# A graph layer in fp32 on four workers: the column sums of chunks of four tiles by 256 columns move from GpSimd to VectorE

## The chip, the cores and the metric

One Trainium2 chip, 8 cores. The odd cores (1, 3, 5, 7) work, each on 2048 of the 8192 rows of the result; the even ones only keep a ScalarE loop running. The metric is the device time in microseconds (us) of the slowest core.

## The reference

```python
def reference(x, adj, W, b):            # x 8192x256, adj 8192x8192, W 256x256, b 256, all fp32
    h = jnp.maximum(_layernorm(x), 0.0)
    deg = adj.sum(axis=1)
    dis = (deg + 1e-8) ** (-0.5)
    a_norm = dis[:, None] * adj * dis[None, :]
    return x + (a_norm @ h) @ W.T + b
```

## The kernel before

Every worker needs the degrees (row sums of `adj`) of all 8192 nodes. For the 48 tiles of 128 nodes that belong to others it loads the whole rows (`rows`, pairs of pieces of 1368 columns), and ScalarE and VectorE each sum one piece of a pair; the next load into a ring slot waits for both sums. Its own rows of `adj` come transposed, as chunks (`turned`) of two tiles by 512 columns or four tiles by 256 columns, 1024 elements a partition, into 36 slots `at` (and now and then into half of `at_sum`). TensorE multiplies each tile with the scaled, normed `x` of its nodes; GpSimd adds each tile into `at_sum`, and what stands there at the end of a part is turned and folded by VectorE into the degrees of the own tiles, in six parts of 4, 4, 2, 2, 2 and 2 tiles. Only then are the `x` tiles of that part scaled, and their products can run. All queues are in order and their order is fixed by steps in the `*_ORDER` lists; a slot is loaded anew once its products and its adds are done. Chunks of four tiles occur in the last four parts alone, 16 of them: 5, 5, 3 and 3.

Of the kernel before, what the change touches and what calls it, by code (L numbers as in the profile page):

```python
# [8 lines left out]
ALU = mybir.AluOpType  # L9
ACT = mybir.ActivationFunctionType  # L10
AX_X = mybir.AxisListType.X
# [9 lines left out]
T = 128  # L21
# [5 lines left out]
BANK = 512  # L27
# [52 lines left out]
LATE = 4  # L80
LATE_FROM = OTHERS - LATE
PARTS = ((0, 4), (4, 4), (8, 2), (10, 2), (12, 2), (14, 2))
# [5 lines left out]
def part_of(m):  # L88
    return max(e for e, (first, _) in enumerate(PARTS) if first <= m)
# [3 lines left out]
CHUNKS = []  # L93
# [40 lines left out]
for _c in range(1, len(CHUNKS)):  # L134
    if _c - 1 not in JOINED and CHUNKS[_c][0] - CHUNKS[_c - 1][0] < JOIN_WITHIN:
        JOINED.add(_c)
ADDED = [0]
for _chunk in CHUNKS:
    ADDED.append(ADDED[-1] + _chunk[3])


def in_part(c, e):
    _, _, _, _, first, count = CHUNKS[c]
    return first < PARTS[e][0] + PARTS[e][1] and PARTS[e][0] < first + count


PART_LAST = [max(c for c in range(len(CHUNKS)) if in_part(c, e)) for e in range(len(PARTS))]
PART_STEP = [CHUNKS[c][0] for c in PART_LAST]

TURN_LAG = (1.1, 0.3, 0.3, 0.2, 0.2, 0.8)  # L150
POWER_LAG, SCALE_LAG, PRODUCT_LAG = 0.1, 0.2, 0.3
TURN_STEP = [step + lag for step, lag in zip(PART_STEP, TURN_LAG)]

# [45 lines left out]
def in_slots(last, first_in_sum_slot):  # L199
# [30 lines left out]
AT_SLOT = _slots[:len(CHUNKS)]  # L230
# [42 lines left out]
    + [(EVICT_STEP[i], 4, "evict", a) for i, a in enumerate(FINAL_QUARTERS)])  # L273
DVE_ORDER = sorted(
    [(LOAD_STEP[q], 0, "sum", q) for q, load in enumerate(LOADS) if load[3] == "dve"]
    + [(n + 1, 1, "degree", n) for n in range(OTHERS)]
    + [(STATS_STEP[i], 2, "stats", i) for i in range(GROUPS)]
    + [(NORM_STEP[n], 3, "norm", n) for n in range(OTHERS)]
# [2 lines left out]
    + [(TURN_STEP[e], 6, "own_degrees", e) for e in range(len(PARTS))]  # L281
    + [(EVICT_STEP[i], 7, "evict", a) for i, a in enumerate(FINAL_QUARTERS)])
POOL_ORDER = sorted(
    [(CHUNKS[c][0], 0, "add", c) for c in range(len(CHUNKS))]
    + [(n + 1, 1, "power", n) for n in range(OTHERS)]
    + [(STATS_STEP[i], 2, "power_var", i) for i in range(1, GROUPS)]
    + [(OWN_STATS_STEP[b], 3, "power_own_var", b) for b in range(QUARTERS)]
# [7 lines left out]
def build_program():  # L295
    nc = bass.Bass("TRN2", target_bir_lowering=False)
# [9 lines left out]
    with ExitStack() as ctx:  # L306
        def sb(name, shape):
            return ctx.enter_context(nc.sbuf_tensor(name, shape, F32))

        def sem(name):  # L310
            return ctx.enter_context(nc.semaphore(name))
# [3 lines left out]
        at_sum = sb("at_sum", [T, OWN])  # L315
# [12 lines left out]
        own_vare = sb("own_vare", [T, QUARTERS, QUARTER_TILES])  # L328
        own_rstd = sb("own_rstd", [T, OWN_TILES])
        blocks = sb("blocks", [T, BANK])  # L330
        warm = sb("warm", [T, 1])
        folded = sb("folded", [T, BANK // QUADRANT])
        parts = sb("parts", [T, OWN_TILES, QUADRANTS + 1])
# [7 lines left out]
        def slot(at_slot):  # L341
            return at[:, at_slot[0], :] if at_slot[0] != SUM_SLOT else at_sum[:, 0:2 * BANK]
# [42 lines left out]
        hd_ready = sem("hd_ready")  # L385
        hd_own_ready = sem("hd_own_ready")
        chunk_added = sem("chunk_added")
        blocks_turned = sem("blocks_turned")
        quadrants_folded = sem("quadrants_folded")
        parts_taken = sem("parts_taken")  # L390
# [6 lines left out]
        late_done = sem("late_done")  # L397
# [36 lines left out]
        def wait_for_chunk(engine, c):  # L434
            engine.wait_ge(chunk_loaded[AT_SLOT[LEADER[c]][0]], 16 * LOADED_USE[c])

        def wait_for_slot(engine, at_slot):

            before = at_slot[2]
            if before is not None:  # L440
                engine.wait_ge(products_done, LAST_OF_CHUNK[before] + 1)
                engine.wait_ge(chunk_added, ADDED[before + 1])
            elif at_slot[0] == SUM_SLOT:
                engine.wait_ge(blocks_turned, HALF_PARTS)

# [223 lines left out]
        def _(dve):  # L669
            def sum_rows(q):  # L670
                if q in SUMS_BEGIN:
                    dve.wait_ge(dege_ready, SUMS_BEGIN[q])
                if q < END_FROM:
                    dve.wait_ge(row_loaded[ROW_SLOT[q // 2][0]], 16 * ROW_SLOT[q // 2][2])
                else:
                    dve.wait_ge(end_loaded[(q - END_FROM) // 2], 16)
                nc.vector.tensor_reduce(row_sum(q), row_piece(q), AX_X, ALU.add).then_inc(dve_summed, 1)  # L677

            def degree(n):
                dve.wait_ge(act_summed, SUMS_END[n]["act"])  # L680
                dve.wait_ge(dve_summed, SUMS_END[n]["dve"])
                nc.vector.tensor_reduce(dis[:, n:n + 1], sums[:, n % SUM_SLOTS, 0:MOST_SUMS + 1], AX_X, ALU.add  # L682
                                        ).then_inc(dege_ready, 1)

            def group_stats(g):
                dve.wait_ge(x_loaded[g % GROUP_SLOTS], 16 * (g // GROUP_SLOTS + 1))
                if g:
                    dve.wait_ge(mv_done, g * GROUP)
                for j in range(GROUP):
                    nc.vector.bn_stats(stats[:, j, :], xs[:, g % GROUP_SLOTS, j, :]).then_inc(stats_done, 1)  # L690
                for j in range(GROUP):
                    dve.wait_ge(stats_done, g * GROUP + j + 1)
                    nc.vector.bn_aggr(mv[:, g % 2, j, :], stats[:, j, :]).then_inc(mv_done, 1)
                dve.wait_ge(mv_done, (g + 1) * GROUP)
                if g:
                    dve.wait_ge(rstd_ready, g)
                nc.vector.tensor_scalar(vare[:, :], mv[:, g % 2, :, 1], LN_EPS, None, ALU.add).then_inc(vare_ready, 1)  # L697

            def norm(n):
                i, j = x_place(n)  # L700
                dve.wait_ge(rstd_ready, i + 1)
                nc.vector.tensor_scalar(hd(n), hd(n), mv[:, i % 2, j, 0:1], rstd[:, i % 2, j:j + 1],  # L702
                                        ALU.subtract, ALU.mult).then_inc(x_normed, 1)
# [15 lines left out]
            def own_norm(m):  # L719
                dve.wait_ge(own_rstd_ready, m // QUARTER_TILES + 1)  # L720
                nc.vector.tensor_scalar(own_hd(m), own_hd(m), own_mv[:, m, 0:1], own_rstd[:, m:m + 1],  # L721
                                        ALU.subtract, ALU.mult).then_inc(own_normed, 1)

            def own_degrees(e):


                first, count = PARTS[e]
                dve.wait_ge(chunk_added, ADDED[PART_LAST[e] + 1])
                if e == 0:
                    dve.wait_ge(late_done, LATE)  # L730
                    dve.wait_ge(fills_ready, FILLS)
                if e:
                    dve.wait_ge(quadrants_folded, e)
                nc.vector.transpose(blocks[:, 0:T * count], at_sum[:, T * first:T * (first + count)]).then_inc(blocks_turned, 1)  # L734
                dve.wait_ge(blocks_turned, e + 1)
                if e:
                    dve.wait_ge(parts_taken, e * QUADRANTS * QUADRANTS)
                nc.vector.tensor_reduce(folded[:, 0:QUADRANTS * count],  # L738
                                        blocks[:, 0:T * count].rearrange("p (b k) -> p b k", k=QUADRANT), AX_X, ALU.add
                                        ).then_inc(quadrants_folded, 1)  # L740
                dve.wait_ge(quadrants_folded, e + 1)
                for to in range(QUADRANTS):
                    for of in range(QUADRANTS):
                        nc.vector.tensor_copy(  # L744
                            parts[to * QUADRANT:(to + 1) * QUADRANT, first:first + count, of],
                            folded[of * QUADRANT:(of + 1) * QUADRANT, 0:QUADRANTS * count].rearrange(
                                "p (m q) -> p m q", q=QUADRANTS)[:, :, to],
                        ).then_inc(parts_taken, 1)
                dve.wait_ge(parts_taken, (e + 1) * QUADRANTS * QUADRANTS)
                nc.vector.tensor_reduce(dege_own[:, first:first + count], parts[:, first:first + count], AX_X, ALU.add  # L750
                                        ).then_inc(dege_own_ready, 1)
# [10 lines left out]
            for _, _, what, i in DVE_ORDER:  # L762
                if what == "sum":
                    sum_rows(i)
                elif what == "degree":
                    degree(i)
                elif what == "stats":
                    group_stats(i)
                elif what == "norm":
                    norm(i)  # L770
                elif what == "own_stats":
                    quarter_stats(i)
                elif what == "own_norm":
                    own_norm(i)
                elif what == "own_degrees":
                    own_degrees(i)
                else:
                    evict(i)
# [12 lines left out]
        def _(pool):  # L791
            def add_chunk(c):
# [3 lines left out]
                for j in range(tiles):  # L796
                    pool.wait_ge(chunk_added, ADDED[c] + j)
                    nc.gpsimd.tensor_tensor(columns, columns, chunk_tile(c, j), ALU.add).then_inc(chunk_added, 1)  # L798
# [107 lines left out]
```

## Time and profile before

| | |
|---|---|
| median of 3 runs | 693.87 us (693.61 to 694.84) |
| the profiled execution | 694.49 us, span of its slowest core (core 1) 693.1 us |
| the other workers' spans | 690.4, 689.8, 689.2 us |
| busy | PE 75%, POOL 57%, DVE 52%, ACT 35% |
| granted TensorE clock, core 1 | 0.884 on average |
| moved | 282.10 MB, mean 407 GB/s |

```profile
PE   0758658555525598876876684899699989999997
DVE  3755554433543274453533744755376655654655
POOL 2633633778998944456666686539887665100005
DMA  7999999999999999999999999999999999999996
GB/s 291 427 421 427 424 424 424 421 421 422 420 420 418 424 386 415 421 422 417 426 423 423 421 409 420 366 411 419 422 378 410 407 422 380 381 416 423 425 415 239
```

A digit is the busy share of one of 40 equal slices (17.3 us each) in tenths; GB/s is what the DMA engines moved in it. POOL is GpSimd, DVE is VectorE, ACT is ScalarE, PE is TensorE, SPq is the sequencer that issues the loads.

### The profile page before, as it was taken

The page shows a single profiled execution, that of the slowest core. Times are in us where ns is not written, and L with a number is a line of the kernel's source. Part 1 is how long each engine was busy: PE and PEld are TensorE (multiplying, and loading weights), DVE is VectorE, ACT ScalarE, POOL GpSimd, SP SyncE. Part 2 cuts the span into 40 slices and gives each one's busy share as a digit, 9 for nine tenths or more (in the row PEclk, how much of TensorE's full clock was granted, in tenths as well). Part 3 has the DMA queues.
Part 4 walks back from the last instruction along what each step waited for, and adds up shares of the span by engine and source line. Part 5 has one row for each costly group of instructions (what it writes and reads, how often), then busy time and mean ns, then how long its engine had stood idle before and what let it go on. Part 6 is the DMA issues. An engine that isn't in the chain of part 4 may idle for free.

```text
span 693.1 us, 6436 instructions; the slowest of 8 cores (666.3 to 693.1 us)
## 1 busy us (share of the span) xinstructions
PE 522.3 (75%) x1272; PEld 260.1 (38%) x1272; DVE 357.8 (52%) x548; ACT 241.6 (35%) x370; POOL 392.3 (57%) x385
## 2 busy tenths in 40 slices
PE   0758658555525598876876684899699989999997
PEld 0423223222212243332332232344235546566886
DVE  3755554433543274453533744755376655654655
ACT  1434333222223153333332333332143334444551
POOL 2633633778998944456666686539887665100005
PEclk9999889887866699987788898899989999999999
DMA  7999999999999999999999999999999999999996
GB/s 291 427 421 427 424 424 424 421 421 422 420 420 418 424 386 415 421 422 417 426 423 423 421 409 420 366 411 419 422 378 410 407 422 380 381 416 423 425 415 239
DMA packets 41223, 282.10 MB, mean 407 GB/s; under 512 B 4576, under 2 KB 4704, under 8 KB 18912
## 3 DMA queue, kind: packets, MB, share of 16 engines
q1 hardware_dynamic: 38304, 276.45, 96.2%
q10 hardware_dynamic: 2880, 5.24, 2.1%
q8 instruction: 11, 0.18, 0.1%
q14 instruction: 28, 0.23, 0.1%
HBM read 279.58 MB, written 2.10 MB: 406 GB/s over the span
## 4 chain that ended last, share of the span: by engine, by line
DMA 69%; DVE 12%; PE 6%; POOL 6%; issue 3%; SPq 1%; ACT 1%; POOLq 1%; DVEq 0%; ACTq 0%
DMA row_sb<-rows 55%; DVE sums L677 8%; DMA at<-rows 6%; PE acc L543 6%; DMA at<-turned 6%; POOL at_sum L798 5%; DMA at<-x_own 3%; DVE parts L744 3%; POOL at L804 1%; POOLq L854 0%; ACT row_sb L613 0%; SPq L482 0%; DVE blocks L734 0%; DVE folded L738 0%; POOL dis_own L825 0%
## 5 line engine op out<-in xcount | busy, mean ns | idle before, releaser
L543 PE MATMUL acc<-at,xs 128*128 128x512 f32 (+1 forms) x752 | 364.2, 645 | 146.0 <-ACT xs L619 146.0
L798 POOL TENSOR_TENSOR at_sum<-at_sum,at 128x512 f32<-128x512 f32 (+1 forms) x282 | 324.6, 1151 | 136.3 <-DMA at<-turned 104.9
L677 DVE TENSOR_REDUCE sums<-row_sb 128x1 f32<-128x1368 f32 (+1 forms) x135 | 212.4, 1574 | 276.0 <-DMA row_sb<-rows 276.0
L543 PEld LDWEIGHTS acc<-at,xs 128*128 128x128 f32 x752 | 160.0, 217 | 345.5 <-issue 342.8
L613 ACT ACTIVATE row_sb<-row_sb 128x1368 f32<-128x1368 f32 (+1 forms) x135 | 180.6, 1338 | 285.4 <-DMA row_sb<-rows 285.0
L543 PE MATMUL acc<-at,hd_own 128*128 128x512 f32 (+1 forms) x280 | 106.4, 532 | 2.7 <-ACT hd_own L643 2.7
L808 POOL TENSOR_TENSOR dis<-dis,mhalf 128x1 f32<-128x1 f32 x48 | 26.4, 551 | 106.1 <-DVE dis L682 106.1
L543 PEld LDWEIGHTS acc<-at,hd_own 128*128 128x128 f32 x280 | 53.0, 190 | 55.4 <-issue 53.5
L619 ACT ACTIVATE xs<-xs,dis 128x256 f32<-128x256 f32 x44 | 22.3, 508 | 106.9 <-POOL dis L808 106.9
L702 DVE TENSOR_SCALAR xs<-xs,mv,rstd 128x256 f32<-128x256 f32 x48 | 33.4, 703 | 1.0 <-POOL rstd L814 1.0
L814 POOL TENSOR_TENSOR rstd<-vare,mhalf 128x2 f32<-128x2 f32 x24 | 17.0, 707 | 22.1 <-DVE vare L697 21.1
L582 PE MATMUL acc<-hW,at 128*128 128x256 f32 x128 | 27.8, 379 | 0.0
L582 PEld LDWEIGHTS acc<-hW,at 128*128 128x128 f32 x128 | 24.3, 190 | 3.3
L744 DVE COPY parts<-folded 32x2 f32<-32x2 f32 (+1 forms) x96 | 23.7, 246 | 3.4
L613 ACT ACTIVATION_READ_ACCUMULATOR row_sb<-row_sb 128x1 f32 x135 | 25.2, 187 | 0.0
L677 DVE TENSOR_REDUCE sums<-at 128x1 f32<-128x1368 f32 (+3 forms) x11 | 14.4, 1316 | 15.3 <-DMA at<-rows 15.3
L690 DVE BATCH_NORM_STATS2 stats<-xs 128x6 f32<-128x256 f32 x48 | 17.8, 413 | 5.8 <-DMA xs<-x_others 5.8
L825 POOL TENSOR_TENSOR dis_own<-dege_own,mhalf 128x2 f32<-128x2 f32 (+1 forms) x6 | 5.1, 856 | 22.7 <-DVE dege_own L750 22.7
L613 ACT ACTIVATE at<-at 128x1368 f32<-128x1368 f32 (+3 forms) x11 | 12.5, 1133 | 11.3 <-DMA at<-rows 11.0
L552 PE MATMUL acc<-hd_own,xs 128*128 128x128 f32 x8 | 2.2, 427 | 17.8 <-DVE xs L702 17.8
L643 ACT ACTIVATE hd_own<-hd_own,dis_own 128x256 f32<-128x256 f32 x16 | 7.0, 498 | 22.9 <-POOL dis_own L825 22.9
L721 DVE TENSOR_SCALAR hd_own<-hd_own,own_mv,own_rstd 128x256 f32<-128x256 f32 x16 | 12.8, 832 | 2.1 <-POOL own_rstd L818 2.1
(42 smaller groups left out, 138.4 us busy)
## 6 DMA issues: line engine op xcount, KB each, us to landing
row_sb<-rows SPq DMA_DIRECT2D x90, 1368.0 KB, 12.0
row_sb<-rows SPq DMA_DIRECT2D x45, 1360.0 KB, 12.6
at<-turned SPq DMA_DIRECT2D x64, 512.0 KB, 13.9
at<-turned SPq DMA_DIRECT2D x31, 1024.0 KB, 12.9
at<-rows SPq DMA_DIRECT2D x6, 1368.0 KB, 15.0
xs<-x_others ACTq DMA_DIRECT2D x20, 256.0 KB, 7.9
at<-rows SPq DMA_DIRECT2D x2, 1360.0 KB, 15.0
hd_own<-x_own SPq DMA_DIRECT2D x4, 512.0 KB, 12.4
```

Source lines behind the costliest of these rows:

```text
L543: last = pe.matmul(acc[h][a][:, at_column:at_column + T * CHUNKS[c][5]], scaled[:, h * T:(h + 1) * T], chunk_tile(c, j), start=(k == FIRST ...
L582: last = pe.matmul(acc[g][a][:, j * FD:(j + 1) * FD], chunk_tile(c, t - CHUNKS[c][2])[:, at_column:at_column + T], hW[:, i, :], start=Fals ...
L613: nc.scalar.activation(row_piece(q), row_piece(q), ACT.Copy, accum_out=row_sum(q)).then_inc(act_summed, 1)
L619: nc.scalar.activation(hd(n), hd(n), ACT.Relu, scale=dis[:, n:n + 1]).then_inc(hd_ready, 1)
L677: nc.vector.tensor_reduce(row_sum(q), row_piece(q), AX_X, ALU.add).then_inc(dve_summed, 1)
L690: nc.vector.bn_stats(stats[:, j, :], xs[:, g % GROUP_SLOTS, j, :]).then_inc(stats_done, 1)
L702: nc.vector.tensor_scalar(hd(n), hd(n), mv[:, i % 2, j, 0:1], rstd[:, i % 2, j:j + 1], ALU.subtract, ALU.mult).then_inc(x_normed, 1)
L721: nc.vector.tensor_scalar(own_hd(m), own_hd(m), own_mv[:, m, 0:1], own_rstd[:, m:m + 1], ALU.subtract, ALU.mult).then_inc(own_normed, 1)
L744: nc.vector.tensor_copy(parts[to * QUADRANT:(to + 1) * QUADRANT, first:first + count, of], folded[of * QUADRANT:(of + 1) * QUADRANT, 0:QUA ...
L798: nc.gpsimd.tensor_tensor(columns, columns, chunk_tile(c, j), ALU.add).then_inc(chunk_added, 1)
L808: nc.gpsimd.tensor_tensor(dis[:, n:n + 1], dis[:, n:n + 1], mhalf[:, 0:1], ALU.pow).then_inc(dis_ready, 1)
L814: nc.gpsimd.tensor_tensor(rstd[:, g % 2, :], vare[:, :], mhalf[:, 0:GROUP], ALU.pow).then_inc(rstd_ready, 1)
```

## The change

For a chunk of four tiles, VectorE sums the four tiles by one strided pass (`p f t`, the reduction runs over `t`) into 256 columns of its own, `fours_sum`; each further chunk of the same part goes to `four_sum` and is added to `fours_sum`. `own_degrees` adds `fours_sum` into `at_sum` before it turns it. GpSimd skips these chunks. Both new buffers are the halves of `blocks`, which the transpose writes. A slot that held such a chunk is released by `chunk_folded` in place of `chunk_added`.

```diff
@@ -134,9 +134,11 @@
 for _c in range(1, len(CHUNKS)):
     if _c - 1 not in JOINED and CHUNKS[_c][0] - CHUNKS[_c - 1][0] < JOIN_WITHIN:
         JOINED.add(_c)
-ADDED = [0]
+FOLD = 4
+ADDED, FOLDED = [0], [0]
 for _chunk in CHUNKS:
-    ADDED.append(ADDED[-1] + _chunk[3])
+    ADDED.append(ADDED[-1] + (_chunk[3] if _chunk[3] < FOLD else 0))
+    FOLDED.append(FOLDED[-1] + (_chunk[3] == FOLD))
 
 
 def in_part(c, e):
@@ -145,6 +147,9 @@
 
 
 PART_LAST = [max(c for c in range(len(CHUNKS)) if in_part(c, e)) for e in range(len(PARTS))]
+PART_LAST_ADDED = [max(c for c in range(len(CHUNKS)) if in_part(c, e) and CHUNKS[c][3] < FOLD) for e in range(len(PARTS))]
+PART_FOLDS = [[c for c in range(len(CHUNKS)) if in_part(c, e) and CHUNKS[c][3] == FOLD] for e in range(len(PARTS))]
+assert sum(PART_FOLDS, []) == sorted(sum(PART_FOLDS, []))
 PART_STEP = [CHUNKS[c][0] for c in PART_LAST]
 
 TURN_LAG = (1.1, 0.3, 0.3, 0.2, 0.2, 0.8)
@@ -273,6 +278,8 @@
     + [(EVICT_STEP[i], 4, "evict", a) for i, a in enumerate(FINAL_QUARTERS)])
 DVE_ORDER = sorted(
     [(LOAD_STEP[q], 0, "sum", q) for q, load in enumerate(LOADS) if load[3] == "dve"]
+    + [(max(CHUNKS[c][0], TURN_STEP[e - 1]), 6 + i / 100, "fold", c) for e, folds in enumerate(PART_FOLDS)
+       for i, c in enumerate(folds, 1)]
     + [(n + 1, 1, "degree", n) for n in range(OTHERS)]
     + [(STATS_STEP[i], 2, "stats", i) for i in range(GROUPS)]
     + [(NORM_STEP[n], 3, "norm", n) for n in range(OTHERS)]
@@ -281,7 +288,7 @@
     + [(TURN_STEP[e], 6, "own_degrees", e) for e in range(len(PARTS))]
     + [(EVICT_STEP[i], 7, "evict", a) for i, a in enumerate(FINAL_QUARTERS)])
 POOL_ORDER = sorted(
-    [(CHUNKS[c][0], 0, "add", c) for c in range(len(CHUNKS))]
+    [(CHUNKS[c][0], 0, "add", c) for c in range(len(CHUNKS)) if CHUNKS[c][3] < FOLD]
     + [(n + 1, 1, "power", n) for n in range(OTHERS)]
     + [(STATS_STEP[i], 2, "power_var", i) for i in range(1, GROUPS)]
     + [(OWN_STATS_STEP[b], 3, "power_own_var", b) for b in range(QUARTERS)]
@@ -328,6 +335,7 @@
         own_vare = sb("own_vare", [T, QUARTERS, QUARTER_TILES])
         own_rstd = sb("own_rstd", [T, OWN_TILES])
         blocks = sb("blocks", [T, BANK])
+        four_sum, fours_sum = blocks[:, 0:BANK // 2], blocks[:, BANK // 2:BANK]
         warm = sb("warm", [T, 1])
         folded = sb("folded", [T, BANK // QUADRANT])
         parts = sb("parts", [T, OWN_TILES, QUADRANTS + 1])
@@ -385,6 +393,9 @@
         hd_ready = sem("hd_ready")
         hd_own_ready = sem("hd_own_ready")
         chunk_added = sem("chunk_added")
+        chunk_folded = sem("chunk_folded")
+        fold_added = sem("fold_added")
+        folds_added = sem("folds_added")
         blocks_turned = sem("blocks_turned")
         quadrants_folded = sem("quadrants_folded")
         parts_taken = sem("parts_taken")
@@ -439,7 +450,10 @@
             before = at_slot[2]
             if before is not None:
                 engine.wait_ge(products_done, LAST_OF_CHUNK[before] + 1)
-                engine.wait_ge(chunk_added, ADDED[before + 1])
+                if CHUNKS[before][3] < FOLD:
+                    engine.wait_ge(chunk_added, ADDED[before + 1])
+                else:
+                    engine.wait_ge(chunk_folded, FOLDED[before + 1])
             elif at_slot[0] == SUM_SLOT:
                 engine.wait_ge(blocks_turned, HALF_PARTS)
 
@@ -721,16 +735,39 @@
                 nc.vector.tensor_scalar(own_hd(m), own_hd(m), own_mv[:, m, 0:1], own_rstd[:, m:m + 1],
                                         ALU.subtract, ALU.mult).then_inc(own_normed, 1)
 
+            def fold_chunk(c):
+                e = part_of(CHUNKS[c][4])
+                wait_for_chunk(dve, c)
+                dve.wait_ge(late_done, LATE)
+                added = sum(len(folds) - 1 for folds in PART_FOLDS[:e] if folds)
+                four = slot(AT_SLOT[c]).rearrange("p (t f) -> p f t", t=FOLD)
+                if c == PART_FOLDS[e][0]:
+                    dve.wait_ge(folds_added, sum(1 for folds in PART_FOLDS[:e] if folds))
+                    nc.vector.tensor_reduce(fours_sum, four, AX_X, ALU.add).then_inc(chunk_folded, 1)
+                    return
+                i = PART_FOLDS[e].index(c) - 1
+                dve.wait_ge(quadrants_folded, e)
+                dve.wait_ge(fold_added, added + i)
+                nc.vector.tensor_reduce(four_sum, four, AX_X, ALU.add).then_inc(chunk_folded, 1)
+                dve.wait_ge(chunk_folded, FOLDED[c + 1])
+                nc.vector.tensor_tensor(fours_sum, fours_sum, four_sum, ALU.add).then_inc(fold_added, 1)
+
             def own_degrees(e):
 
 
                 first, count = PARTS[e]
-                dve.wait_ge(chunk_added, ADDED[PART_LAST[e] + 1])
+                dve.wait_ge(chunk_added, ADDED[PART_LAST_ADDED[e] + 1])
                 if e == 0:
                     dve.wait_ge(late_done, LATE)
                     dve.wait_ge(fills_ready, FILLS)
                 if e:
                     dve.wait_ge(quadrants_folded, e)
+                if PART_FOLDS[e]:
+                    dve.wait_ge(chunk_folded, FOLDED[PART_FOLDS[e][-1] + 1])
+                    dve.wait_ge(fold_added, sum(len(folds) - 1 for folds in PART_FOLDS[:e + 1] if folds))
+                    columns = at_sum[:, T * first:T * (first + count)]
+                    nc.vector.tensor_tensor(columns, columns, fours_sum, ALU.add).then_inc(folds_added, 1)
+                    dve.wait_ge(folds_added, sum(1 for folds in PART_FOLDS[:e + 1] if folds))
                 nc.vector.transpose(blocks[:, 0:T * count], at_sum[:, T * first:T * (first + count)]).then_inc(blocks_turned, 1)
                 dve.wait_ge(blocks_turned, e + 1)
                 if e:
@@ -764,6 +801,8 @@
                     sum_rows(i)
                 elif what == "degree":
                     degree(i)
+                elif what == "fold":
+                    fold_chunk(i)
                 elif what == "stats":
                     group_stats(i)
                 elif what == "norm":
```

## Rows read from the trace of the kernel before

**Rows 1.** Timeline of VectorE: start us, us, engine, line, what [idle before].
```profile
497.69 1.58 DVE L677 TENSOR_REDUCE sums<-row_sb 128x1 f32<-128x1368 f32 x1 [2.73 <-DMA row_sb<-rows]
505.27 0.45 DVE L734 STREAM_TRANSPOSE blocks<-at_sum 128x256 f32<-128x256 f32 x1 [6.00 <-POOL at_sum L798]
...
506.41 5.97 DVE L744 COPY parts<-folded 32x2 f32<-32x2 f32 x16
...
565.35 0.45 DVE L734 STREAM_TRANSPOSE blocks<-at_sum 128x256 f32<-128x256 f32 x1 [2.65 <-POOL at_sum L798]
...
566.49 3.03 DVE L744 COPY parts<-folded 32x2 f32<-32x2 f32 x16
```

**Rows 2.** Stretches of core 1: busy us by engine, granted clock, DMA share, GB/s.
```profile
500.00:510.00 10.00, 6.75 (x9) 2.91 (x10) 4.20 (x11) 3.27 (x5) 8.85 (x11) 0.53 1.01 421
510.00:520.00 10.00, 9.07 (x22) 3.75 (x21) 8.18 (x15) 4.06 (x7) 7.44 (x11) 1.00 0.91 346
520.00:530.00 10.00, 10.00 (x29) 5.25 (x28) 5.26 (x10) 3.05 (x5) 8.23 (x13) 1.00 0.98 400
570.00:580.00 10.00, 8.55 (x24) 4.57 (x25) 6.06 (x7) 4.49 (x8) 7.01 (x10) 1.00 0.95 362
580.00:590.00 10.00, 10.00 (x37) 6.74 (x36) 6.06 (x11) 4.38 (x7) 4.11 (x6) 1.00 0.96 404
590.00:600.00 10.00, 10.00 (x33) 5.98 (x32) 8.47 (x24) 5.15 (x8) 1.32 (x2) 1.00 0.95 371
600.00:610.00 10.00, 10.00 (x34) 6.18 (x33) 4.70 (x9) 4.03 (x8) 1.26 (x2) 1.00 0.94 388
```

**Rows 3.** Groups from 450 to 600 us: count, busy us, mean ns, idle before.
```profile
L798 POOL TENSOR_TENSOR at_sum<-at_sum,at 128x256 f32<-128x256 f32 x60 | 43.5, 725 | 10.3 <-DMA at<-turned 2.7
...
L677 DVE TENSOR_REDUCE sums<-row_sb 128x1 f32<-128x1368 f32 x21 | 33.1, 1576 | 34.5 <-DMA row_sb<-rows 34.5
...
L677 DVE TENSOR_REDUCE sums<-row_sb 128x1 f32<-128x1360 f32 x10 | 15.6, 1565 | 10.2 <-DMA row_sb<-rows 10.2
```

## The prediction

> Where the change acts, from about 450 to 600 us, the DMA queues set the pace: the whole span runs at a DMA share near 1 and about 420 GB/s, and the change moves no byte. What it can win is only the time in which those queues run short. They do so after VectorE has stood still: it sits 6.0 us before the transpose of the third part at 505.27 and 2.7 us before that of the fifth, each time until GpSimd's last add [rows 1], the row loads that wait for VectorE's sums are issued late, and 510 to 520 us moves 346 GB/s and 570 to 580 us 362 GB/s where the stretch before has 421 [rows 2].
>
> The change takes 64 adds of 725 ns (60 stand in this stretch), 46 us, from GpSimd [rows 3]. VectorE gets 16 strided passes over 1024 elements, by the 1368 elements in 1.58 us [rows 1] about 1.2 us each, and 16 adds of some 0.4 us, so about 26 us in a stretch where it stands idle 34.5 + 10.2 us for row loads [rows 3]. Both waits for GpSimd go, as does a share of the slow copies behind them (16 in 5.97 us there, 3.03 us at the fifth part) [rows 1].
>
> The sum: the two dips are worth 10 x (1 - 346/421) = 1.8 us and 10 x (1 - 362/421) = 1.4 us; the other low stretches between 520 and 610 us (400, 404, 371, 388 GB/s) hold another 2.9 us, of which earlier products, since TensorE idles ahead of 510 us [rows 2], may win a third. Against that stand about 1.5 us for VectorE waiting in order for chunks that land behind the rows it should be summing. Net 2 to 3 us off 693.9.
>
> The strongest way to the other side: if the strided passes take twice what the contiguous ones suggest, or their waits hold up row sums, the ring of row slots runs dry more often than now, and the time ends near 697 us.
>
> I predict 691.5 us, 688.5 to 695.3 in 8 of 10 cases; faster by over 0.2% 0.52, within 0.2% 0.32, slower 0.16.

## The result and the profile after

The changed kernel takes 698.72 us (median of 6 runs, 697.99 to 701.04) beside 693.76 us for the kernel before (6 runs, 692.58 to 694.84): a ratio of 1.0072, 95% interval 1.005 to 1.0093, so about 5 us slower. The forecast was 691.5 us (688.5 to 695.3). The profiled execution of the changed kernel has spans of 695.3, 696.6, 694.0 and 694.5 us on the four workers.

The page of the changed kernel (its slowest core is core 3; that of before is core 1): busy tenths and GB/s in 40 slices of 17.4 us, then groups with count, busy us, mean ns and idle before:

```profile
DVE  4755554433543374543443743847798878654645
...
POOL 2633633778998944556657676546413421000005
...
GB/s 304 426 423 425 423 425 424 421 419 422 420 421 419 424 372 410 425 421 421 423 425 420 424 396 418 372 403 420 422 387 398 384 409 353 383 413 421 425 418 241
```

```profile
L691 DVE TENSOR_REDUCE sums<-row_sb 128x1 f32<-128x1368 f32 (+1 forms) x135 | 212.3, 1574 | 243.3 <-DMA row_sb<-rows 243.2
L837 POOL TENSOR_TENSOR at_sum<-at_sum,at 128x512 f32<-128x512 f32 x222 | 281.1, 1266 | 134.9 <-DMA at<-turned 111.4
...
L751 DVE TENSOR_REDUCE blocks<-at 128x256 f32<-128x1024 f32 x11 | 21.4, 1942 | 8.1 <-DMA at<-turned 7.1
```

GpSimd's adds are 222 in place of 282, as meant. VectorE stands at 7 7 9 8 8 7 8 tenths from the 28th slice to the 34th (470 to 592 us), where it stood at 5 3 7 6 6 5 5; the 32nd and the 34th move 384 and 353 GB/s, where they moved 407 and 380. A strided pass takes 1.94 us for 1024 elements, longer than a row sum of 1368.

VectorE of the changed kernel on core 1, from the last row sum ahead of the third part's transpose to the next one: start us, duration us, line, what [idle before]. It answers to [rows 1].

```profile
497.13 1.58 DVE L691 TENSOR_REDUCE sums<-row_sb 128x1 f32<-128x1368 f32 x1
501.63 1.38 DVE L769 TENSOR_TENSOR at_sum<-at_sum,blocks 128x256 f32<-128x256 f32 x1 [2.92 <-POOL at_sum L837]
503.11 0.45 DVE L771 STREAM_TRANSPOSE blocks<-at_sum 128x256 f32<-128x256 f32 x1
...
504.25 3.03 DVE L781 COPY parts<-folded 32x2 f32<-32x2 f32 x16
...
507.63 1.92 DVE L746 TENSOR_REDUCE blocks<-at 128x256 f32<-128x1024 f32 x1
509.46 0.41 DVE L716 TENSOR_SCALAR xs<-xs,mv,rstd 128x256 f32<-128x256 f32 x1
509.78 1.93 DVE L751 TENSOR_REDUCE blocks<-at 128x256 f32<-128x1024 f32 x1
511.82 0.42 DVE L753 TENSOR_TENSOR blocks<-blocks 128x256 f32<-128x256 f32 x1
512.16 1.57 DVE L691 TENSOR_REDUCE sums<-row_sb 128x1 f32<-128x1368 f32 x1
```

The wait for GpSimd is 2.92 us in place of 6.00, and the 16 copies take 3.03 us in place of 5.97. But before the next row sum there now stand two passes of the fourth part and an add. From the row sum at 497.13 to the one at 512.16 are 15.0 us; before it was 15.2 us, 497.69 to 512.92. What was won stands in the queue as passes. And VectorE doesn't catch up: before, it idled 3.9 us for rows to land by 522.5; now no row of its timeline from 503.11 to 539.60 us has an idle time for rows, as three more passes with their adds come by 527.

Stretches of the same core: busy us of PE, PEld, DVE, ACT and POOL, granted clock, DMA share, GB/s; they answer to [rows 2].

```profile
500.00:510.00 10.00, 6.55 (x16) 2.74 (x15) 7.34 (x23) 2.94 (x5) 4.51 (x4) 1.00 1.01 421
510.00:520.00 10.00, 10.00 (x29) 5.16 (x28) 9.54 (x10) 2.57 (x5) 0.54 (x1) 1.00 0.90 345
520.00:530.00 10.00, 6.58 (x20) 3.39 (x18) 9.20 (x13) 2.87 (x4) 0.84 (x2) 1.00 0.97 397
570.00:580.00 10.00, 9.32 (x26) 4.54 (x25) 9.43 (x9) 4.93 (x8) 1.33 (x2) 1.00 0.93 361
580.00:590.00 10.00, 10.00 (x37) 6.85 (x37) 8.78 (x13) 3.54 (x6) 1.26 (x2) 1.00 0.93 351
590.00:600.00 10.00, 10.00 (x32) 5.89 (x31) 8.20 (x25) 4.69 (x10) 1.31 (x2) 1.00 0.96 380
600.00:610.00 10.00, 10.00 (x34) 6.14 (x33) 4.90 (x9) 3.99 (x6) 0.70 (x1) 1.00 0.95 373
```

Both dips that were to close are there, 345 and 361 GB/s, and 580 to 610 us have sunk from 404, 371 and 388 to 351, 380 and 373. VectorE is busy 9.54 us of 10 in 510 to 520. This is seen also where the row loads are issued. First the sequencer's waits on core 3 of the kernel before, then of the changed one (line, releaser, us in total, times, longest):

```profile
SPq L476 <- ACT row_sb L613: 428.3, 123, 8.8
...
SPq L476 <- DVE sums L677: 35.1, 17, 8.3
```

```profile
SPq L490 <- ACT row_sb L627: 406.9, 121, 7.1
SPq L490 <- DVE sums L691: 68.9, 29, 9.2
```

Row loads were held up by VectorE's sums 17 times for 35.1 us; now it is 29 times for 68.9 us. Most of that stands in place of waits for ScalarE's sums of the same pairs, which fell from 428.3 to 406.9 us: both kinds together grew by 12.4 us. On this core no wait of the sequencer is put down to GpSimd's adds in the kernel before, nor to the passes or the adds in the changed one; for chunk slots it waits for TensorE's products alone, 38.1 us before and 31.1 us now. So the passes act through the row slots. The longest wait comes right behind the third part. The loads that the sequencer of core 3 issues there, first in the kernel before, then in the changed one:

```profile
504.30 0.33 SPq L493 DMA_DIRECT2D at<-turned  x1
513.36 0.33 SPq L482 DMA_DIRECT2D row_sb<-rows  x1
```

```profile
501.68 0.33 SPq L496 DMA_DIRECT2D row_sb<-rows  x1
502.10 0.38 SPq L525 DMA_DIRECT2D hd_own<-x_own  x1
502.63 0.33 SPq L507 DMA_DIRECT2D at<-turned  x1
515.58 0.33 SPq L496 DMA_DIRECT2D row_sb<-rows  x1
```

From 502.63 to 515.58 us not one load is issued, 13.0 us, where it was 9.1 us. The load at 515.58 follows the row sum that begins on this core at 513.92.

The mean rates of the four workers, from windows of each of them (GB/s), for all kernels of this document. The rates are those of the one profiled execution of each kernel, the ratios those of all its runs:

| kernel | 500 to 540 us | 540 to 610 us | ratio to before (95%) |
|---|---|---|---|
| before | 406.0 | 406.3 | 1 |
| changed | 390.3 | 386.3 | 1.0072 (1.005 to 1.0093) |
| pass over one tile of four | 416.8 | 396.3 | 0.9999 (0.9988 to 1.0009) |
| pass over neighbouring elements | 408.3 | 398.0 | 1.0022 (1.0009 to 1.0035) |
| GpSimd's adds kept as well | 351.3 | 384.5 | 1.0122 (1.0102 to 1.0142) |
| fourth part on GpSimd | 419.8 | 390.5 | 1.0036 (1.0017 to 1.0055) |
| no sums of these chunks | 418.5 | 401.5 | 0.9973 (0.9959 to 0.9986) |
| only the fourth part on VectorE | 377.5 | 398.0 | 1.0065 (1.0045 to 1.0086) |

For the changed kernel, 40 x (406.0 - 390.3)/421 + 70 x (406.3 - 386.3)/421 = 1.5 + 3.3 = 4.8 us of transfer time missed, nearly all of the 5 us. Ahead of 500 us the rates of the two kernels agree within about 3 GB/s (from 440 to 500 us, 404 and 405).

### The profile page after: what moved, and what is told of

It reads as the page before. It is cut to its first block, busy times and chain, and to the rows that moved or that the text cites. A ratio compares the mean times of both kernels' runs of the same rounds, so it can differ in the third digit from the quotient of the medians.

```text
span 696.6 us, 6408 instructions; the slowest of 8 cores (666.4 to 696.6 us)
## 1 busy us (share of the span) xinstructions
PE 521.8 (75%) x1272; PEld 260.0 (37%) x1272; DVE 389.7 (56%) x580; ACT 240.9 (35%) x370; POOL 346.3 (50%) x321
## 4 chain that ended last, share of the span: by engine, by line
DMA 69%; DVE 15%; PE 8%; issue 4%; POOL 2%; SPq 1%; POOLq 1%; DVEq 0%; ACT 0%; ACTq 0%
DMA row_sb<-rows 53%; DVE sums L691 10%; PE acc L557 8%; DMA at<-rows 6%; DMA at<-turned 6%; DMA at<-x_own 3%; DVE blocks L751 2%; DVE parts L781 2%; POOL at_sum L837 1%; POOLq L893 0%; POOL at L843 0%; SPq L496 0%; DVE at_sum L769 0%; DVE blocks L771 0%; DVE folded L775 0%
## 5 line engine op out<-in xcount | busy, mean ns | idle before, releaser
L837 POOL TENSOR_TENSOR at_sum<-at_sum,at 128x512 f32<-128x512 f32 x222 | 281.1, 1266 | 134.9 <-DMA at<-turned 111.4
L751 DVE TENSOR_REDUCE blocks<-at 128x256 f32<-128x1024 f32 x11 | 21.4, 1942 | 8.1 <-DMA at<-turned 7.1
L781 DVE COPY parts<-folded 32x2 f32<-32x2 f32 (+1 forms) x96 | 20.3, 212 | 3.8 <-DVE folded L775 0.5
L711 DVE TENSOR_SCALAR vare<-mv 128x2 f32<-128x2 f32 x24 | 12.2, 508 | 4.1 <-DVE mv L707 4.0
```

Source lines behind the costliest of these rows:

```text
L751: nc.vector.tensor_reduce(four_sum, four, AX_X, ALU.add).then_inc(chunk_folded, 1)
L781: nc.vector.tensor_copy(parts[to * QUADRANT:(to + 1) * QUADRANT, first:first + count, of], folded[of * QUADRANT:(of + 1) * QUADRANT, 0:QUA ...
```

## The experiments

Theory A: the length of VectorE's new work, in line ahead of row sums, holds the row slots and starves the DMA queues. Rival B: where VectorE stands in line for chunks still to land, not how long it works. Rival C: something on GpSimd's side, slots released at other times.

### The pass over one tile of four

```diff
-                four = slot(AT_SLOT[c]).rearrange("p (t f) -> p f t", t=FOLD)
+                four = slot(AT_SLOT[c]).rearrange("p (t f) -> p f t", t=FOLD)[:, :, 0:1]
```

> The changed kernel, but each of the 16 strided passes on VectorE reads one tile of 256 columns in place of four, so three quarters of these chunks are left out of the own degrees; all waits, the order of every queue, the 16 small adds and GpSimd's work are those of the changed kernel. Theory A (the length of the passes, 1.93 us each, in line ahead of the row sums, keeps row slots from being loaded anew): a pass falls to about 0.4 us, some 24 us of VectorE's time go, and the time comes back to 693.9 or below, 691 to 694 us. Theory B (it is where VectorE stands in line, waiting for chunks to land ahead of the row sums, and not how long it works): the time stays at 697 to 699 us.

Measured: 692.99 us beside 693.07, ratio 0.9999 (0.9988 to 1.0009). The passes take 0.42 us, and on core 3 the row sum behind the third part comes at 509.75:

```profile
504.74 3.02 DVE L781 COPY parts<-folded 32x2 f32<-32x2 f32 x16
...
508.11 0.42 DVE L746 TENSOR_REDUCE blocks<-at 128x256 f32<-128x256 f32 x1
...
508.88 0.42 DVE L751 TENSOR_REDUCE blocks<-at 128x256 f32<-128x256 f32 x1
...
509.75 1.57 DVE L691 TENSOR_REDUCE sums<-row_sb 128x1 f32<-128x1368 f32 x1
```

The queue, the waits and the order are those of the changed kernel; VectorE even waits longer for chunks to land, 15.2 us ahead of these passes on core 3 where it was 7.1 us. The whole loss is gone nevertheless. B falls as its cause: the 24 us of pass time make the loss. The sequencer's waits on core 3 fall with it, from 68.9 to 49.2 us for VectorE's sums:

```profile
SPq L490 <- ACT row_sb L627: 417.6, 124, 7.1
SPq L490 <- DVE sums L691: 49.2, 24, 5.9
```

Level with the kernel before doesn't mean that the waits are free: this kernel also has GpSimd's relief, which the run without any sums prices below.

### The pass over neighbouring elements

```diff
-                four = slot(AT_SLOT[c]).rearrange("p (t f) -> p f t", t=FOLD)
+                four = slot(AT_SLOT[c]).rearrange("p (f t) -> p f t", t=FOLD)
```

> The changed kernel, but the pass takes four neighbouring elements in place of the four tiles' elements 256 apart; the same 1024 elements into 256 sums (other sums, so the own degrees are others). If the stride of 1024 bytes makes the pass long (1.88 ns an element against 1.15 in the row sums), it falls to about 1.2 us, 12 us of VectorE's time go, and by theory A half of the loss, to about 696 us. If the 256 separate sums make it long, it stays at 1.93 us and the time at 698.7 us. Theory B: 698.7 us either way.

Measured: 694.71 us, ratio 1.0022 (1.0009 to 1.0035). The group of the passes, core 3, from 440 to 620 us:

```profile
L751 DVE TENSOR_REDUCE blocks<-at 128x256 f32<-128x1024 f32 x11 | 13.4, 1220 | 10.5 <-DMA at<-turned 10.1
```

The same 1024 elements into the same 256 sums take 1.22 us in place of 1.94. So the stride makes 0.72 us a pass, 11.5 us in all, and with neighbours 0.5% of the time is gone, about 3.5 of the 5 us, more than the half that was expected (the two intervals leave room for 1.7 to 5.2 us). VectorE's gain was even less than 11.5 us, since the twelve adds behind the passes took 7.9 us in place of 5.7. The three of them that took over a microsecond make the difference.

### GpSimd's adds kept as well

```diff
-    ADDED.append(ADDED[-1] + (_chunk[3] if _chunk[3] < FOLD else 0))
+    ADDED.append(ADDED[-1] + _chunk[3])
...
-    [(CHUNKS[c][0], 0, "add", c) for c in range(len(CHUNKS)) if CHUNKS[c][3] < FOLD]
+    [(CHUNKS[c][0], 0, "add", c) for c in range(len(CHUNKS))]
...
-                if CHUNKS[before][3] < FOLD:
-                    engine.wait_ge(chunk_added, ADDED[before + 1])
-                else:
+                engine.wait_ge(chunk_added, ADDED[before + 1])
+                if CHUNKS[before][3] == FOLD:
                     engine.wait_ge(chunk_folded, FOLDED[before + 1])
...
-                    nc.vector.tensor_tensor(columns, columns, fours_sum, ALU.add).then_inc(folds_added, 1)
```

> The changed kernel with GpSimd's 64 adds of these chunks put back as in the kernel before, and a slot released after both; VectorE still does the 16 passes and 12 adds, but their sum is not added to at_sum, so the result is the reference's. Theory A (VectorE's added time alone makes the loss; what GpSimd is relieved of is worth nothing or little): as slow as the changed kernel or somewhat slower, 698.5 to 701 us. Theory C (the loss comes from GpSimd's side: slots released at another time, powers and loads that now collide): back near 694 to 696 us.

Measured: 702.00 us, ratio 1.0122 (1.0102 to 1.0142). Slower than A said (701 us at most), and C falls. The stretch from 500 to 540 us on core 3:

```profile
500.00:540.00 40.00, 30.93 (x70) 14.78 (x71) 33.49 (x61) 12.03 (x19) 25.29 (x32) 0.85 0.88 351
```

351 GB/s. On top of VectorE's passes stand again the waits for GpSimd. So GpSimd's relief is worth something beside loaded VectorE, 0.5% (1.0122 against 1.0072); it is too little to pay for the passes.

### The fourth part's chunks left to GpSimd

```diff
+ON_POOL = (3,)
+def folds_on_dve(chunk):
+    return chunk[3] == FOLD and part_of(chunk[4]) not in ON_POOL
```

(used in place of every test of `CHUNKS[c][3]` against `FOLD`)

> The changed kernel with the fourth part's five chunks left to GpSimd, as before; the third, fifth and sixth parts' eleven stay on VectorE. Theory A1 (the loss is made where the passes stand closest together: the fourth part's five passes and four adds, 11.4 us of 22 us from 509 to 531 us in which VectorE is 94% busy): over half of the loss goes, to 694.5 to 696 us. Theory A2 (each pass costs alike, wherever it stands): 5 of 16 passes less, a loss of 4.9 us falls to 3.4, about 697.2 us.

Measured: 695.49 us, ratio 1.0036 (1.0017 to 1.0055). Half of the loss is gone. Beside the 693.76 us that the expectation reckoned with, A1 is 1.0011 to 1.0032 and A2 1.0050; the interval holds A2 and most of A1, so this run alone doesn't decide. Its rates do say where: 500 to 540 us runs at 419.8 GB/s, above the kernel before, and what is left is missed behind 540 us (390.5), where the fifth and sixth parts' passes are.

### No sums of these chunks at all

```diff
-    + [(max(CHUNKS[c][0], TURN_STEP[e - 1]), 6 + i / 100, "fold", c) for e, folds in enumerate(PART_FOLDS)
-       for i, c in enumerate(folds, 1)]
...
-                else:
-                    engine.wait_ge(chunk_folded, FOLDED[before + 1])
...
-                if PART_FOLDS[e]:
+                if False:
```

> The changed kernel without any sums of the 16 four-tile chunks: neither VectorE nor GpSimd adds them, so they are missing from the own degrees, and a slot that held one is released by its products alone. GpSimd is relieved of 46 us as in the changed kernel, VectorE gets no work. This is the gross worth of the relief. The prediction's terms (1.8 + 1.4 + 1.0 us) say 689 to 690 us beside a kernel before of 693.1, a ratio near 0.994. If GpSimd's adds were hardly ever what the row loads wait for (theory A in its strict form: only VectorE's length counts), it is 692 to 693.5 us, a ratio of 0.998 to 1.0005.

Measured: 691.34 us beside 693.30, ratio 0.9973 (0.9959 to 0.9986): the relief by itself is worth 1.9 us, less than half of the 4.2 us that the prediction's terms came to, and not nothing, though the interval touches the 0.998 at which the strict form of A begins. Beside it the kernel with the short passes is 0.26% slower (0.9999 against 0.9973), about 1.8 us: that is what VectorE's waits for chunks, 16 passes of 0.42 us and 16 adds cost together, without the length of the passes. GpSimd of the kernel before, core 3, ahead of the third part's transpose, then of this one:

```profile
491.49 5.28 POOL L798 TENSOR_TENSOR at_sum<-at_sum,at 128x256 f32<-128x256 f32 x5
...
497.41 3.32 POOL L798 TENSOR_TENSOR at_sum<-at_sum 128x256 f32<-128x256 f32 x4
...
501.20 8.97 POOL L798 TENSOR_TENSOR at_sum<-at_sum,at 128x512 f32<-128x512 f32 x8
```

```profile
494.91 0.54 POOL L843 TENSOR_TENSOR dis<-dis,mhalf 128x1 f32<-128x1 f32 x1 [1.80 <-DVE dis L692]
500.14 5.49 POOL L833 TENSOR_TENSOR at_sum<-at_sum,at 128x512 f32<-128x512 f32 x4 [4.69 <-DMA at<-turned]
```

Before, GpSimd works from 491 us without a gap (the two steps left out are short powers). Here it sits idle until 500 us for the part's last chunk to land, and adds it then: VectorE's wait ahead of the transpose shrinks from 5.96 us on this core to 3.88 us, no further.

```profile
502.98 0.45 DVE L767 STREAM_TRANSPOSE blocks<-at_sum 128x256 f32<-128x256 f32 x1 [3.88 <-POOL at_sum L833]
...
508.68 1.57 DVE L687 TENSOR_REDUCE sums<-row_sb 128x1 f32<-128x1368 f32 x1
```

### Only the fourth part on VectorE

```diff
-ON_POOL = (3,)
+ON_POOL = (2, 4, 5)
```

> The kernel before with only the fourth part's five chunks summed by VectorE; those of the third, fifth and sixth parts are left to GpSimd. Theory A1 (the loss is made where the passes stand closest together, behind the transpose of the third part): over half of the loss, 1.004 to 1.007 times the kernel before, 696 to 698 us. Theory A2 (each pass costs alike): 5 of 16 passes, a ratio near 1.002, 694.6 us.

Measured: 697.31 us, ratio 1.0065 (1.0045 to 1.0086). Five of the 16 passes make nearly the whole loss; A2 (1.002) lies outside. VectorE of core 3:

```profile
504.55 0.45 DVE L778 STREAM_TRANSPOSE blocks<-at_sum 128x256 f32<-128x256 f32 x1 [5.94 <-POOL at_sum L844]
...
510.05 1.94 DVE L753 TENSOR_REDUCE blocks<-at 128x256 f32<-128x1024 f32 x1
...
512.22 1.94 DVE L758 TENSOR_REDUCE blocks<-at 128x256 f32<-128x1024 f32 x1
...
514.61 1.57 DVE L698 TENSOR_REDUCE sums<-row_sb 128x1 f32<-128x1368 f32 x1
```

and the stretch behind the transpose:

```profile
510.00:520.00 10.00, 10.00 (x27) 4.86 (x26) 9.60 (x9) 3.15 (x6) 1.25 (x2) 1.00 0.78 295
```

295 GB/s; the other workers move 296, 290 and 277 in this stretch. The fourth part's passes stand in the order behind the transpose of the third, which writes where `four_sum` lies; so two of them, 3.88 us, come exactly when VectorE hasn't summed a row since 497.03 us: the next row sum begins 17.6 us after the last one, in the kernel before on the same core 15.2 us. In this run the third part's chunks are GpSimd's, so VectorE's 5.94 us wait for it stands as before; the 0.65% is therefore the price of the five passes on top of that wait, and not to be added to the 0.36% of the run without them.

## Why the prediction was wrong

**The main cause of the outcome.** The changed kernel is 0.72% slower, since VectorE's 16 strided passes of 1.94 us stand in its in-order queue ahead of row sums that the next row loads wait for. With the passes cut to 0.42 us each (they sum one tile of four), and every wait and order left as it was, the kernel took 692.99 us beside 693.07, a ratio of 0.9999 (0.9988 to 1.0009): the whole loss is made by their length. Row loads waited for VectorE's sums 68.9 us in place of 35.1 us on the same core, for both summing engines together 12.4 us more, and the transfers missed 4.8 us from 500 to 610 us.

The ratios split the outcome into what was won and what was paid. With no sums of these chunks on either engine the kernel took 691.34 us beside 693.30 (0.9973, 0.9959 to 0.9986): GpSimd's relief wins 1.9 us. Short passes with their waits and adds bring the ratio to 0.9999, passes over neighbouring elements of 1.22 us each to 1.0022, the real ones of 1.94 us to 1.0072. So VectorE's new work cost 1.8 + 1.6 + 3.5 = 6.9 us, where the prediction took off 1.5 us; the first two of these differences are known to about 1.2 us, the last to 1.7 us.

**The DMA queues set the pace, and VectorE holds them up where it stands still: right.** The rates of 500 to 540 and 540 to 610 us moved with the time: 406 and 406 GB/s in the kernel before, 390 and 386 in the changed one, 351 and 385 in the slowest (702.00 us, with GpSimd's adds kept beside VectorE's passes), 419 and 402 in the fastest (691.34 us). By the mean over both stretches the eight kernels stand in the order of their ratios, but for the kernel before and the one with short passes, whose times are level.

**A pass of 1024 elements takes 1.2 us, as 1368 neighbouring ones take 1.58 us: the step that was mis-sized.** It takes 1.94 us; with neighbouring elements, the same count into the same sums, 1.22 us, and then the kernel is only 0.22% slower (0.09 to 0.35%). The stride cost 11.5 us of VectorE and about 0.5% of the time. The passes and adds came to 39 us of VectorE's time, where 26 us were forecast. The Trainium skill, in "Advanced Engine Details and Errata", section "SBUF Cachelines", says that a stream needs "at least two hits on a cacheline to absorb SRAM access latency", with 16 bytes to a line; the trace agrees in direction, as the slow pass steps by 1024 bytes and the fast one by 4. The prediction's own rival had named just this, passes of twice the length, with 697 us; they were 1.6 times as long, and the time was 698.72 us.

**VectorE has 44.7 us of idle time, which takes in 26 us of work: the step that failed.** The prediction's sum had no term for the time of the passes themselves, only 1.5 us for waits. Even at the length forecast, 1.22 us, the kernel was 0.22% slower than the one before where 2 to 3 us were to be won, and the work had cost 1.0022 against 0.9973, 3.4 us. Idle time summed over 150 us says nothing about where the work lands. The fourth part's five passes stand behind the transpose of the third, since it writes where the sums of all but the first go, and two of them stand ahead of the row sum that is overdue. With these five alone on VectorE the kernel took 697.31 us beside 693.30 (1.0065, 1.0045 to 1.0086), with 277 to 296 GB/s on the four workers from 510 to 520 us: a loss nearly as large as that of all sixteen, though in that run the third part's wait for GpSimd stood as before, and each of these ratios is net of another share of GpSimd's relief, so they aren't to be added up. With these five alone left to GpSimd 500 to 540 us ran at 420 GB/s and the ratio was 1.0036 (1.0017 to 1.0055).

**Both waits of VectorE for GpSimd go: wrong.** Ahead of the third part's transpose VectorE still waits 2.9 us in place of 6.0 us, and with no sums of these chunks at all 3.9 us, since GpSimd then waits for the part's last two-tile chunk to land and must still add it. A backlog had hidden a load behind it. Ahead of the fifth part's transpose it is 2.1 us in place of 2.7. There the kernel before had no backlog to take away: GpSimd's last two adds had themselves waited for their chunk, as its timeline on core 1 shows.

```profile
562.49 2.69 POOL L798 TENSOR_TENSOR at_sum<-at_sum,at 128x512 f32<-128x512 f32 x2 [0.75 <-DMA at<-turned]
```

**The two low stretches behind these waits are worth 1.8 and 1.4 us, and the others a third of 2.9: about double.** With the sums left out of both engines the kernel took 691.34 us beside 693.30, 0.27% less (0.14 to 0.41%), 1.9 us. Two reasons are seen: the wait shrinks by a third only; and the rows came from the worst of the four workers, where 510 to 520 us moved 346 GB/s and another one had 386. By the means of the four, 373 GB/s there and 400 GB/s from 570 to 580 us, the two stretches are worth 1.1 and 0.5 us. In that run 500 to 540 us rises to 418.5 GB/s from 406.0, worth 1.2 us, but 540 to 610 us falls to 401.5 from 406.3. So its rates account for 0.4 of the 1.9 us; why the later stretch falls wasn't taken apart.

**The slow copies behind the third part's wait go: right, and small.** 16 copies take 3.03 us in place of 5.97. The Trainium skill, "SBUF — State Buffer", section "Who interferes with whom", names copies among the instructions that can lock the port pair shared with GpSimd; the trace agrees, as they are long where GpSimd adds beside them and short where it is idle.

**1.5 us for VectorE waiting on chunks that land behind the rows: not measured alone.** With the short passes VectorE waited 15.2 us for chunks ahead of them, on one core, and the kernel was 1.8 us slower than the one with no sums at all. That is the price of the waits, 16 short passes and 16 adds together; how much of it the waits make stays open.

## What to carry to other kernels

Before work is moved to an engine with idle time, find what waits for that engine in order, and lay the new work against the moments when that queue is already late: here five passes right behind a stretch of 15 us without a row sum cost 0.65%, and the kernel with the other eleven alone lost 0.36%, each net of what GpSimd's relief gave it. Take the duration of a strided pass from a row with the same stride, not from a contiguous one. A wait that is put down to a backlog may have a load right behind it, so its removal is worth only the part above that load, and a rate that is read from the slowest core should be held against its neighbours.

## What the hardware showed

- VectorE's fp32 `tensor_reduce` of 128 x 1024 into 256 sums: 1.94 us where the four summands lie 1024 bytes apart, 1.22 us where they are neighbours, 0.42 us over 256 elements. A reduction of 1368 elements into one sum is 1.58 us in the same kernels, so the 256 separate outputs cost nothing that shows.
- A VectorE add of 256 columns with two inputs takes 0.43 us with GpSimd idle. The twelve adds behind the passes took 0.48 us on average in the changed kernel, 0.61 us with GpSimd's adds kept beside them (four workers), and 0.66 us with passes over neighbouring elements, where two of the three long ones, 1.53 and 1.39 us, ran beside an add of GpSimd.
